# Slot attention: six copies from VectorE to ScalarE, and three convolution operations placed apart

## The diff under test

The three plain copies from `UR` into the stacked levels of `AL`, and the three from `UL` into `PM`, go from VectorE to ScalarE, with two new semaphores. `AL`'s copies stand behind the exponentials, `PM`'s behind the `XR` activations. The three convolution operations of a step, which stood together at its end, are placed ahead of the maximum, behind the bias, and at the end.

```diff
-    PMS = NF + 2
+    PMS = NF + 1
...
             pe.wait_ge(S["dve_A"], s + 1)
+            pe.wait_ge(S["act_AL"], s + 1)
...
+        def act_AL(act, es):
+
+            act.wait_ge(S["pe_A"], es + 1)
+            after(act, S["pe_S"], es)
+            A = UR[:, 1]
+            nc.scalar.activation(AL[0:HALF, L64], A[0:HALF, :, HALF:P], ACT.Copy)
+            nc.scalar.activation(AL[HALF:HALF + QTR, L32, :, 0:QTR], A[0:QTR, :, QTR:HALF], ACT.Copy)
+            nc.scalar.activation(AL[HALF + QTR:P, L32, :, QTR:HALF], A[HALF:HALF + QTR, :, HALF + QTR:P], ACT.Copy)\
+                .then_inc(S["act_AL"], 1)
+
+        def act_far(act, s):
+
+            act.wait_ge(S["pe_P"], s)
+            after(act, S["pe_O"], s - 1)
+            nc.scalar.activation(PM[0:HALF, :, HALF:P], UL[0:HALF, L64], ACT.Copy)
+            nc.scalar.activation(PM[0:QTR, :, QTR:HALF], UL[HALF:HALF + QTR, L32, :, 0:QTR], ACT.Copy)
+            nc.scalar.activation(PM[HALF:HALF + QTR, :, HALF + QTR:P], UL[HALF + QTR:P, L32, :, QTR:HALF], ACT.Copy)\
+                .then_inc(S["act_far"], 1)
+
...
             last.then_inc(S["act_a"], 1)
             if nxt:
+                act_AL(act, nxt[3])
                 act_XR(act, *nxt)
+            if prev:
+                act_far(act, s)
             if n < NC - 1:
...
-        def dve_conv(dve, h, hp, p):
+        def dve_conv(dve, h, hp, p, backs=range(1, KW)):
...
-            for back in range(1, KW):
+            for back in backs:
...
             dve.wait_ge(S["pe_A"], es + 1)
-            after(dve, S["act_a"], es)
+            dve.wait_ge(S["act_AL"], es + 1)
             after(dve, S["pe_S"], es)
             A = UR[:, 1]
-            nc.vector.tensor_copy(AL[0:HALF, L64], A[0:HALF, :, HALF:P])
-            nc.vector.tensor_copy(AL[HALF:HALF + QTR, L32, :, 0:QTR], A[0:QTR, :, QTR:HALF])
-            nc.vector.tensor_copy(AL[HALF + QTR:P, L32, :, QTR:HALF], A[HALF:HALF + QTR, :, HALF + QTR:P])
...
-            dve.wait_ge(S["pe_P"], s)
-            after(dve, S["pe_O"], s - 1)
-            nc.vector.tensor_copy(PM[0:HALF, :, HALF:P], UL[0:HALF, L64])
-            nc.vector.tensor_copy(PM[0:QTR, :, QTR:HALF], UL[HALF:HALF + QTR, L32, :, 0:QTR])
-            nc.vector.tensor_copy(PM[HALF:HALF + QTR, :, HALF + QTR:P], UL[HALF + QTR:P, L32, :, QTR:HALF]).then_inc(S["dve_PM"], 1)
+            dve.wait_ge(S["act_far"], s)
...
+            if conv:
+                dve_conv(dve, *conv, (1,))
             dve.wait_ge(S["pe_R"], s + 1)
             nc.vector.tensor_reduce(negmax[:], UR[:, 0], X, ALU.max, negate=True).then_inc(S["dve_max"], 1)
             dve.wait_ge(S["dve_max"], s + 1)
             nc.vector.tensor_scalar(bias[:], negmax[:], SCALE, None, ALU.mult).then_inc(S["dve_bias"], 1)
+            if conv:
+                dve_conv(dve, *conv, (2,))
...
             if conv:
-                dve_conv(dve, *conv)
+                dve_conv(dve, *conv, (3,))
```

More of the change, by code:

```diff
@@ L361, in slot_attention @@
             "pe_S pe_St pe_kv pe_A pe_R pe_XR pe_P pe_ss pe_SkT pe_T pe_proj pe_Xend pe_O "
-            "act_kv act_a act_XR act_Sk act_Xend act_O act_piece act_tap act_tanh act_sq act_F "
+            "act_kv act_a act_AL act_far act_XR act_Sk act_Xend act_O act_piece act_tap act_tanh act_sq act_F "
             "dve_prod dve_KV dve_max dve_bias dve_A dve_PM dve_aF dve_conv dve_silu dve_ss dve_g1 dve_far "
@@ L709, in dve_back @@
         def dve_back(dve, s):
-            dve.wait_ge(S["pe_P"], s)
-            after(dve, S["pe_O"], s - 1)
-            nc.vector.tensor_copy(PM[0:HALF, :, HALF:P], UL[0:HALF, L64])
-            nc.vector.tensor_copy(PM[0:QTR, :, QTR:HALF], UL[HALF:HALF + QTR, L32, :, 0:QTR])
-            nc.vector.tensor_copy(PM[HALF:HALF + QTR, :, HALF + QTR:P], UL[HALF + QTR:P, L32, :, QTR:HALF]).then_inc(S["dve_PM"], 1)
+            dve.wait_ge(S["act_far"], s)
             for x, size in enumerate(LEVELS[:NF]):
-                dve.wait_ge(S["dve_PM"], PMS * (s - 1) + x + 1)
+                if x:
+                    dve.wait_ge(S["dve_PM"], PMS * (s - 1) + x)
                 nc.vector.tensor_copy(seen[:], ones[:])
@@ L720, in dve_back @@
                                           together(UL[:, x], size)).then_inc(S["dve_PM"], 1)
-            dve.wait_ge(S["dve_PM"], PMS * (s - 1) + NF + 1)
+            dve.wait_ge(S["dve_PM"], PMS * (s - 1) + NF)
             nc.vector.tensor_copy(seen[:], ones[:])
@@ L971, in _ @@
             act_rows(act, *first)
+            act.wait_ge(S["zeros_set"], 3)
+            act_AL(act, 0)
             act_XR(act, *first)
@@ L974, in _ @@
             heads(act, act_step)
+            act_far(act, NC * H)
             act_out(act, H - 1, NC - 1, NC * H)
```

## The computation

```python
q = short_conv(h @ Wq, cq)          # 4 taps along time, then silu
k = short_conv(h @ Wk, ck)
v = short_conv(h @ Wv, cv)
w = l2norm(short_conv(h @ Ww, cv))
g = log_sigmoid(h @ Wf1 @ Wf2)
beta = sigmoid(h @ Wb)

def step(carry, xs):
    Sk, Sv = carry
    q_t, k_t, v_t, w_t, g_t, b_t = xs
    gt = exp(g_t)
    bw = b_t[:, :, None] * w_t
    Sk = Sk * gt[:, :, None, :] + k_t[..., :, None] * bw[:, :, None, :]
    Sv = Sv * gt[..., None] + bw[..., None] * v_t[:, :, None, :]
    s = einsum('bhd,bhdm->bhm', q_t, Sk) * SCALE
    a = softmax(s, axis=-1)
    o_t = einsum('bhm,bhmd->bhd', a, Sv)
    return (Sk, Sv), o_t
```

## Baseline

| what | value |
| --- | --- |
| time, median of 3 runs | 2140.22 us (2124.39 to 2141.17) |
| the profiled execution: time, span | 2126.33 us, 2124.5 us |
| TensorE matmuls (PE), busy | 1681.3 us, 79% |
| VectorE (DVE), busy | 1285.5 us, 61% |
| ScalarE (ACT), busy | 817.3 us, 38% |
| GpSimd (POOL), busy | 561.9 us, 26% |
| 300 to 1200 us, inside slot attention: PE, DVE, ACT, POOL busy | 706.85, 692.64, 421.42, 391.12 us |
| granted TensorE clock in that stretch | 0.88 |

### One profiled run, no edit

One profiled execution on the slowest core, in us unless ns is written; L12 is line 12 of the kernel. 1 busy time (PEld: TensorE's weight loads), 2 busy tenths in 40 slices (PEclk: granted clock), 3 DMA queues, 4 the chain that ended last, 5 costly groups with the idle time before them and its releaser, 6 DMA issues. The chain is left out here.

```text
span 2124.5 us, 26989 instructions
## 1 busy us (share of the span) xinstructions
PE 1681.3 (79%) x8688; PEld 1275.1 (60%) x8688; DVE 1285.5 (61%) x3038; ACT 817.3 (38%) x1752; POOL 561.9 (26%) x725
## 2 busy tenths in 40 slices
PE   6358887877877878878788777779899968779998
PEld 2126666766666666666566667557566634765665
DVE  4366778767877877867877785234443322554442
ACT  3444454444444535535444443254221113222221
POOL 0154246336426515614623641021000000000000
PEclk9678998988988988988888898889899979889999
DMA  1600001000000000000000000361000010000000
GB/s 52 212 20 3 28 18 28 18 16 27 18 26 18 18 28 18 21 22 18 27 16 18 27 8 11 99 186 60 0 1 0 0 35 0 1 1 0 1 0 20
DMA packets 63902, 59.66 MB, mean 28 GB/s; under 512 B 12513, under 2 KB 58146, under 8 KB 62498
## 3 DMA queue, kind: packets, MB, share of 16 engines
q1 hardware_dynamic: 63778, 58.34, 9.1%
HBM read 40.50 MB, written 17.83 MB: 27 GB/s over the span
## 5 line engine op out<-in xcount | busy, mean ns | idle before, releaser
L492 PE MATMUL gsa_UR<-const,gsa_PT 128*128 128x128 f32 x736 | 150.7, 383 | 229.8 <-DVE gsa_PT L734 229.7
L641 DVE SCALAR_TENSOR_TENSOR gsa_raw<-gsa_pieceT,gsa_taps,gsa_raw 128x1022 f32<-128x1022 f32 (+2 forms) x192 | 278.1, 1448 | 18.6 <-ACT gsa_raw L537 14.0
L390 PE MATMUL gsa_V<-hT,gsa_weights 128*128 128x512 f32 x512 | 241.0, 615 | 49.5 <-DMA gsa_weights<-in_L_attn_a_Ww 27.4
L492 PEld LDWEIGHTS gsa_UR<-const,gsa_PT 128*128 128x128 f32 x736 | 127.8, 200 | 241.2 <-DVE gsa_PT L734 241.2
L1297 PE MATMUL ffn_ps_up<-w_up,ffn_hc 128*128 128x512 f32 x512 | 236.4, 606 | 0.0
L608 ACT ACTIVATE gsa_a<-gsa_UR,gsa_bias 128x128 f32<-128x128 f32 x128 | 45.9, 363 | 411.3 <-DVE gsa_bias L751 411.3
L390 PEld LDWEIGHTS gsa_V<-hT,gsa_weights 128*128 128x128 f32 x512 | 96.2, 198 | 151.8 <-issue 134.5
L819 POOL TENSOR_TENSOR gsa_F<-gsa_sum 128x512 f32<-128x512 f32 x32 | 36.7, 1146 | 475.5 <-DVE gsa_sum L697 475.5
L1297 PEld LDWEIGHTS ffn_ps_up<-w_up,ffn_hc 128*128 128x128 f32 x512 | 94.1, 194 | 100.2 <-issue 100.2
L1363 ACT ACTIVATE ffn_tg<-ffn_ps_up 128x512 f32<-128x512 f32 x64 | 38.2, 597 | 298.1 <-PE ffn_ps_up L1297 298.1
L1440 DVE SCALAR_TENSOR_TENSOR ffn_sg<-ffn_tg,ffn_ps_up 128x512 f32<-128x512 f32 x64 | 44.0, 687 | 143.0 <-ACT ffn_tg L1363 143.0
(11 more groups left out here) (266 smaller groups left out, 3956.4 us busy)
## 6 DMA issues: line engine op xcount, KB each, us to landing
n_scratch<-decay_n SPq DMA_DIRECT2D x16, 512.0 KB, 4.9
gsa_sum<-n_scratch SPq DMA_DIRECT2D x16, 512.0 KB, 3.8
o_scratch<-gsa_o SPq DMA_DIRECT2D x64, 128.0 KB, 2.0
gate_o<-o_scratch SPq DMA_DIRECT2D x8, 1024.0 KB, 5.4
gsa_weights<-in_L_attn_a_Wq SPq DMA_DIRECT2D x16, 128.0 KB, 2.4
gsa_weights<-in_L_attn_a_Wk SPq DMA_DIRECT2D x16, 128.0 KB, 2.4
gsa_weights<-in_L_attn_a_Wv SPq DMA_DIRECT2D x16, 128.0 KB, 2.5
gsa_weights<-in_L_attn_a_Ww SPq DMA_DIRECT2D x16, 128.0 KB, 2.4
```

The costliest lines, as they stand in the source:

```text
L390: last = nc.tensor.matmul(V[:, x], weights[:, hp, names.index(order[p]), k, :], hT[:, k, x * T:(x + 1) * T], start=k == 0, stop=k == KC - 1)
L492: last = nc.tensor.matmul(UR[:, 0, b, :], PT[:, x, b, :], ident, is_transpose=True, start=x == 0, stop=x == parts - 1)
L641: nc.vector.scalar_tensor_tensor(raw[:, p % 2, :, back:T], pieceT[:, p % 2, :, 0:T - back], taps[:, hp, j, KW - 1 - back:KW - back], raw[: ...
```

## Measured

The changed kernel took 1981.46 us (median of 4 runs, 1979.98 to 1986.55). The kernel before took 2133.85 us (median of 4 runs, 2124.39 to 2141.17). Against 2124.53 us the change takes off 143 us, against 2133.85 us 152 us.

The account below looks back on a forecast made before the run. VectorE's late tail, which TensorE awaits, was taken as the bound. Some 2.3 us off it, less 0.6 to 0.8 us, left about 1.5 us; 64 steps give 96 us from 2135 us: 2040 us, range 1990 to 2100 us.

Parts of the forecast that it names:

- a loss of 0.6 to 0.8 us a step: Slot attention: 0.6 to 0.8 us lost to ScalarE's later work, TensorE's clock and slower convolutions beside GpSimd, leaving about 1.5 us.
- VectorE's tail (what it does last in a step) bounds the step: Slot attention: TensorE idles 4.0 us a step for VectorE's last product, late because silu and three convolution operations end its step.
- Some 2.3 us leave the tail: End of VectorE's step: two convolution operations, at least 1.28 us each, move earlier; some 2.3 us leave the tail.
- the predicated copies (VectorE's masked copies into `PM`) would start 0.3 us later: VectorE's predicated copies, after the far copies move to ScalarE: their start was put about 0.3 us later than before.
- some 1.2 us later: Far copies on ScalarE, behind four XR activations: they end some 1.2 us later than VectorE's did on ScalarE's own clock.
- ScalarE's shift: ScalarE's work after the copies it takes over: it comes later, one of three losses together put at 0.6 to 0.8 us.
- The term for TensorE's clock: TensorE in slot attention: its clock counted as a loss, one of three together put at 0.6 to 0.8 us a step.
- 2.3 - 0.8 = 1.5 us: Per step of slot attention: some 2.3 us off the tail, less 0.6 to 0.8 us lost, about 1.5 us remaining.
- The convolutions beside GpSimd: VectorE's convolution operations: slower beside GpSimd, one of three losses together put at 0.6 to 0.8 us a step.

## Review

### Why the time fell by more than was predicted

The main cause of the gain is what was forecast. TensorE's sums for the softmax wait for VectorE, whose step ended with silu and three convolution operations. Two of those now stand earlier. With that part alone the kernel took 1988.76 us against 2124.53 us, a ratio of 0.9356 beside the whole change's 0.9292. With the six copies alone it took 2125.61 us, a ratio of 0.9997. About nine tenths of the gain are the operations placed apart. The gain was larger than forecast because the forecast took off a loss of 0.6 to 0.8 us a step that did not come.

The numbers by step below are means over heads 2 to 13 of the two traces, counted from the start of a step's maximum; a step is of kind n = 0 to 3 by its chunk in the head.

Step by step:

- **VectorE's tail (what it does last in a step) bounds the step: right.** TensorE's wait ahead of the sums fell from 4.0 to 2.0 us a step. With only one of the two operations moved (and no copy) the kernel took 2075.81 us, 51 us less than the kernel before; with both it took 136 us less.
- **Some 2.3 us leave the tail: right in size.** The sums start 2.1 us earlier after the maximum, in the mean of the four kinds of step. That the mean comes so near is partly luck: it is an average of 3.3, 2.1, 0.0 and 3.1 us in n = 0 to 3, more than the forecast in two kinds and nothing in one. The two convolution operations are 2.55 us.
- **With the copies on ScalarE the predicated copies (VectorE's masked copies into `PM`) would start 0.3 us later: right for the copies alone, wrong for the whole change, and small.** With the six copies alone moved they started 0.34 us later (5.16 us after the maximum instead of 4.82); with the whole change 0.15 us earlier (4.67), and the last product that the output waits for ended 0.25 us earlier (7.46 us instead of 7.71). The clock can explain most of that: in the kernel before with extra matmuls, which raised the clock and moved no operation, that product ended 0.19 us earlier (7.52 us). ScalarE's longer order cost VectorE 1.4 us a step of new waiting, but VectorE had no copies to make in it. The forecast's "some 1.2 us later" for ScalarE's far copies doesn't come out of the step it was read from: its terms end at 820.75 us there, and VectorE's last far copy ended at 820.85 us.
- **A further 0.6 to 0.8 us would be lost to ScalarE's shift, TensorE's clock and convolutions beside GpSimd: this is the step that failed.** The forecast put a size on the three together and gave no share to any. Measured, 0.2 us of the 2.3 us was missing when the sums started, and 0.5 us was gained behind their start. The term for TensorE's clock has the wrong sign: with less idle time ahead of the sums the granted clock of the stretch rose from 0.88 to 0.93, the time at the lower of its two levels (1.2 GHz, not 2.4) fell from 290 to 130 us between the first and the last sums, and the sums, which are on the chain, last 0.67 us a step less (1.78 us against 2.46). Of that 0.17 us is given back, as the maximum waits for the convolution operation ahead of it. So 2.1 + 0.5 = 2.6 us a step stand where 2.3 - 0.8 = 1.5 us were forecast. (64 such steps would be 167 us. The first and the last heads gained less: the two traces differ by 145 us from the first maximum to the last, and the medians by 152 us.) Of ScalarE's shift a new wait of TensorE for ScalarE's `XR` activations is seen, 0.2 us a step (9.9 us by 55 steps).
- **The convolutions beside GpSimd: a small loss; the large one beside GpSimd was not in the forecast.** The three operations took 4.52 us a step after and 4.33 us before (their means by shape added up); 1.1 us was lost between the maxima of n = 1 and n = 2. In n = 2 three small VectorE copies (`c_far`, scale factors of the next head) at the end of the step took 4.75 us in place of 0.51 us. They ate the whole gain there: the convolution left in that tail took 2.29 us where three had taken 5.95 us, and yet the next sums start 17.29 us after the maximum, and did at 17.30. These losses lie inside the 2.1 us above.

How much of the 152 us is the clock's can't be given exactly; it rose with the operations placed apart alone, too (sums of 310 ns a matmul, and 394 ns before). In the kernel before, with extra matmuls in TensorE's idle time, the lower clock's time fell to the same 130 us and the sums became 0.73 us shorter a step, and the kernel took 2118.64 us, 6 us less: n = 2 lost 1.1 us again, beside GpSimd. As an estimate from these numbers, the clock is worth between 6 us (what that kernel gained) and 0.86 us a step (the 0.67 us by which the sums are shorter, and the 0.19 us by which the last product ended earlier with the clock alone), 6 to 55 us of 152. The clock is a helper here; by itself it gave a ratio of 0.9967. Where VectorE came in time behind the sums it paid: in the changed kernel, with extra matmuls ahead of the sums of n = 3, the only ones that were still slow, those sums became 0.86 us shorter and the step 0.76 us, and the kernel took 1969.37 us.

A page of the Trainium skill bears on this, "TensorE: Matmul & The Clock Gate", section "HAM oscillation — how this bites in real kernels": a kernel whose TensorE idles between bursts falls back to the lower clock round after round, and it reckons the cost as half the time at that level. The traces agree on the first: in the kernel before the sums of n = 2 and n = 3 stood behind 3.8 and 5.5 us of idle time and took 425 ns a matmul; after the change those of n = 1 and n = 2 stood behind 1.2 and 1.7 us and took 277 ns, and those of n = 3, still behind 5.9 us, 424 ns. The cost doesn't follow that reckoning here: the kernel before with extra matmuls had 160 us less at the lower level, for which the reckoning gives an estimate of 80 us, and gained 6 us.

### What to carry to other kernels

When two engines take turns, as here, an operation is worth about its duration on the side that the partner waits for, and next to nothing in an idle time of its own engine: two convolution operations out of the tail gave 136 us, six copies, in whose place VectorE then waited, gave nothing. Move the work that nobody waits for out of the tail into the gaps, and count each kind of step by itself. Where a change shortens the idle time ahead of a burst of matmuls on the chain, don't book a loss for the clock unseen: here the granted clock rose. Before small VectorE operations are left at the end of a step, look at what GpSimd does at that time: 0.51 us of copies became 4.75 us here.

### What the runs showed of the hardware that was not expected

A VectorE copy of 32x8 elements took 0.165 us in the kernel before and 2.29 us in the kernel after, where it began just behind a GpSimd product over 1024 elements a partition and ended with it; on ScalarE it took 0.20 us. Likewise the `tensor_scalar` over 128x2 elements took 0.17 us, or 1.85 us beside such a product. The maximum (`tensor_reduce`, which reads PSUM) took its usual 0.41 us during the very same product. The Trainium skill's page "SBUF — State Buffer", section "Who interferes with whom", states that VectorE and GpSimd share one pair of ports, that the second to come is blocked for the whole instruction, that copies and `tensor_scalar` can take the pair, and that `tensor_reduce` never does so on trn2. These durations agree with it: the copy ended within 0.03 us of GpSimd's product and the bias within 0.02 us, and the maximum was not held up.

A convolution operation (two inputs in SBUF) took 1.28 us alone, 2.29 us at the end of n = 2 in the kernel after, and 3.39 us there in the kernel before. Moving VectorE's work did not remove such turns: with the small copies moved to ScalarE, the step n = 2 fell from 20.15 to 16.69 us and n = 3 rose from 13.23 to 16.90 us, where the softmax's bias now met GpSimd's last product; the kernel took 1990.05 us.
